# Drains between GpSimd's pieces, and a new order of the first tile's value units, in a macaron layer on eight cores

### What is the reference?

```python
x = x + 0.5 * ffn(layernorm(x), rhs)          # int8-rounded matmul, 1024 x 1024
x = x + attn(layernorm(x), ...)
x = x + 0.5 * ffn(layernorm(x), rhs)
# attn: q, k = x @ Wq, x @ Wk (512 wide);  v, g = x @ Wv, x @ Wg (1024 wide)
#       gk = log_sigmoid(x @ Wgk1 @ Wgk2 + bgk2) / 16
#       for each token:  h = h * exp(gk) + k v^T ;  o = (q * scale) h
#       o = rms_norm(o) * gnw * silu(g) ;  return o @ Wo
# x: 16384 x 1024, float32
```

### What does the change do?

GpSimd gets a drain (wait until its earlier instructions have written) between neighbouring pieces of 256 columns, and, in the splits of Wv and Wk, between neighbouring chunks. The first tile's two value units become one function: high by high for both halves, low by high for both halves, the second tile's transposes, then high by Wv's low part for both halves. VectorE takes the first tile's low part between the two steps of the second tile's residual, and ScalarE copies the second tile's high part before the first tile's values.

```diff
+    def pe_v_first(e):
+        ps = [unit(e, "v", 0, 0, h) for h in range(2)]
+        e.wait_ge(*at("a_uh", 0, 0))
+        for k, (x, lo) in enumerate(((UTH, 0), (UTL, 0), (UTH, 1))):
+            if k == 1:
+                e.wait_ge(*at("v_ul", 0, 0))
+            for h in range(2):
+                for dt in range(8):
+                    if h == 0 and k != 1:
+                        e.wait_ge(*at("g_wvl" if lo else "a_wvh", dt))
+                    c = lo * 8 * D + dt * D + h * 512
+                    ins = e.matmul(ps[h], x[:, dt * 256:dt * 256 + 128], WV[:, c:c + 512],
+                                   start=(k + dt == 0), stop=(k == 2 and dt == 7))
+                if k == 2:
+                    done(ins, "t_v", 0, 0, h)
+            if k == 1:
+                pe_u(e, 0, 1)
...
         for r in range(NP):
-            pe_v(e, r, 0, 0)
             if r == 0:
-                pe_u(e, 0, 1)
-                pe_v(e, r, 0, 1)
+                pe_v_first(e)
                 pe_z(e, r)
...
         dve_u(e, 0, 0)
-        dve_apply(e, 0, 1)
+        dve_f1(e, 0, 1)
         dve_ul(e, 0, 0)
+        dve_x2(e, 0, 1)
         dve_u(e, 0, 1)
...
         for r in range(NP):
-            act_v(e, r, 0, 0)
             if r == 0:
                 act_uh(e, 0, 1)
+                act_v(e, r, 0, 0)
                 act_v(e, r, 0, 1)
...
-    def pieces(n):
-        return [slice(i, i + 256) for i in range(0, n, 256)]
+    def pieces(e, n):
+        for i in range(0, n, 256):
+            if i > 0:
+                e.drain()
+            yield slice(i, i + 256)
...
             hi, lo = WV[:, c * D:(c + 1) * D], WV[:, (8 + c) * D:(9 + c) * D]
-            for p in pieces(D):
+            if c > 0:
+                e.drain()
+            for p in pieces(e, D):
                 ins = e.tensor_tensor(lo[:, p], WVS[c][:, p], hi[:, p], ALU.subtract)
```

More of the change, by code:

```diff
@@ L368, in pe_v @@
             for dt in range(8):
-                if (r, il, h) == (0, 0, 0) and n < 16:
-                    e.wait_ge(*at("g_wvl" if lo else "a_wvh", dt))
                 c = lo * 8 * D + dt * D + h * 512
@@ L596, in tensor_body @@
             else:
+                pe_v(e, r, 0, 0)
                 pe_z(e, r)
@@ L1342, in gpsimd_body @@
             e.wait_ge(d_wk[c // 4], 16 * 4)
-            for p in pieces(KD):
+            if c > 0:
+                e.drain()
+            for p in pieces(e, KD):
                 ins = e.tensor_copy(WK[:, c * KD:(c + 1) * KD][:, p], WKS[c][:, p])
@@ L1373, in gpsimd_body @@
             if w == "wo":
-                for p in pieces(ncol):
+                for p in pieces(e, ncol):
                     ins = e.tensor_scalar(s[:, p], s[:, p], GNP[:, 0:1], 1.0, ALU.mult, op1=ALU.mult)
```

### What did one profiled run look like?

One profiled execution on the slowest core, in us unless ns is written; L12 is line 12 of the kernel. 1 busy time (PEld: TensorE's weight loads), 2 busy tenths in 40 slices (PEclk: granted clock), 3 DMA queues, 4 the chain that ended last, 5 costly groups with the idle time before them and its releaser, 6 DMA issues.

```text
span 1146.6 us, 22049 instructions; the slowest of 8 cores (1138.6 to 1146.6 us)
## 1 busy us (share of the span) xinstructions
PE 1078.6 (94%) x8499; PEld 698.8 (61%) x8572; DVE 662.0 (58%) x1082; ACT 322.4 (28%) x568; POOL 191.1 (17%) x334
## 2 busy tenths in 40 slices
PE   4778989999999999999899999999999999999997
PEld 3335555668668667757757847847858744444443
DVE  6866656635555555465464474474431467666667
ACT  4721313122432442442441441441441420000000
POOL 0698888810000000000000000000000000000000
PEclk9988989999999999999999999999999999999999
DMA  8614333312212312212222122041036323444442
GB/s 265 169 58 127 111 128 112 129 38 74 57 37 75 57 38 75 38 56 75 33 52 69 25 75 65 23 81 47 2 74 195 101 65 101 129 131 127 144 131 92
DMA packets 89334, 99.79 MB, mean 87 GB/s; under 512 B 66192, under 2 KB 66192, under 8 KB 89232
## 3 DMA queue, kind: packets, MB, share of 16 engines
q1 hardware_dynamic: 67824, 78.46, 24.5%
q0 software_dynamic: 4224, 14.68, 4.0%
q10 hardware_dynamic: 17184, 5.25, 2.4%
HBM read 53.81 MB, written 29.36 MB: 73 GB/s over the span
## 4 chain that ended last, share of the span: by engine, by line
PE 84%; DVE 6%; DMA 3%; issue 2%; DVEq 2%; ACT 2%; POOL 1%; ACTq 0%; SPq 0%; POOLq 0%
PE PS L372 18%; PE PS L419 17%; PE PS L435 15%; PE PS L554 14%; PE PS L345 6%; PE PS L575 4%; DMA UTH<-BC 2%; PE PS L403 2%; PE PS L484 1%; PE PS L503 1%; PE PS L524 1%; PE PS L535 1%; PE PS L448 1%; DVE BC L858 1%; PE PS L511 1%
## 5 line engine op out<-in xcount | busy, mean ns | idle before, releaser
L372 PE MATMUL PS<-WV,UTH 128*128 128x512 bf16 x682 | 162.3, 387 | 16.7 <-DMA UTH<-BC 10.4
L554 PE MATMUL PS<-WV,WQ 128*128 128x512 bf16 x752 | 167.1, 379 | 1.1 <-issue 0.3
L554 PEld LDWEIGHTS PS<-WV,WQ 128*128 128x128 bf16 x768 | 74.9, 98 | 90.7 <-issue 0.7
L435 PE MATMUL PS<-UTH,WG 128*128 128x256 bf16 x1024 | 129.2, 273 | 0.0
L372 PEld LDWEIGHTS PS<-WV,UTH 128*128 128x128 bf16 x704 | 67.0, 99 | 99.6 <-issue 28.6
L1406 POOL TENSOR_SCALAR HBD<-HS,PAR 128x256 f32<-128x256 f32 x32 | 17.9, 572 | 652.8 <-PE PS L511 534.4
L435 PEld LDWEIGHTS PS<-UTH,WG 128*128 128x128 bf16 x1024 | 97.5, 98 | 18.7 <-issue 5.9
L419 PE MATMUL PS<-UTH,WK 128*128 128x256 bf16 x704 | 88.5, 274 | 0.0
L372 PE MATMUL PS<-WV,UTL 128*128 128x512 bf16 x339 | 84.7, 387 | 0.7
L345 PE MATMUL PS<-WF,UQT 128*128 128x512 bf16 x305 | 72.0, 388 | 9.8 <-ACT VS L1106 5.2
L419 PEld LDWEIGHTS PS<-UTH,WK 128*128 128x128 bf16 x704 | 69.4, 99 | 12.3 <-issue 0.6
(11 more groups left out here) (199 smaller groups left out, 1624.7 us busy)
## 6 DMA issues: line engine op xcount, KB each, us to landing
XS<-x SPq DMA_DIRECT2D x20, 512.0 KB, 4.3
x2s<-XS SPq DMA_DIRECT2D x16, 512.0 KB, 3.3
os<-OFS SPq DMA_DIRECT2D x16, 512.0 KB, 2.9
WQ<-os SPq DMA_DIRECT2D x16, 512.0 KB, 6.0
WK<-x2s SPq DMA_DIRECT2D x16, 512.0 KB, 4.8
y<-WK SPq DMA_DIRECT2D x15, 512.0 KB, 2.6
WG<-wf SPq DMA_DIRECT2D x8, 512.0 KB, 14.6
WQ<-wv SPq DMA_DIRECT2D x4, 512.0 KB, 18.6
```

Source lines behind the costliest of these rows:

```text
L372: ins = e.matmul(ps, x[:, dt * 256 + il * 128:dt * 256 + (il + 1) * 128], WV[:, c:c + 512], start=(n == 0), stop=(n == 23))
L435: ins = e.matmul(ps[:, m * 256:(m + 1) * 256], WG[:, c:c + 128], x[:, dt * 256:(dt + 1) * 256], start=(n == 0), stop=(n == 23))
L554: ins = e.matmul(ps, OT[t % 4][:, b:b + 128], WV[:, c:c + 512], start=(n == 0), stop=(n == 23))
```

### How fast was the old version?

| | |
|---|---|
| median time of 3 runs | 1143.99 us (1143.67 to 1144.4) |
| the profiled execution's own time | 1148.13 us |
| its span on the slowest core (core 4) | 1146.6 us |
| spans of the 8 cores | 1138.6 to 1146.6 us |
| TensorE (matmul) busy in the span | 1078.6 us (94%) |
| VectorE busy | 662.0 us (58%) |
| ScalarE busy | 322.4 us (28%) |
| GpSimd busy | 191.1 us (17%) |

### Faster or slower?

Run time went up by 4.7%.

The change makes the kernel slower: 1197.19 us median (1196.74 to 1197.94) against 1143.83 us, ratio 1.0467 with a 95% interval of 1.0449 to 1.0486, or 53.4 us. The profiled execution of after took 1197.61 us, its slowest core (core 4) 1196.1 us. All ratios here, those of the experiments too, leave out executions in which a die ran at a lowered clock; of one experiment, the new order alone, that leaves two executions of four.

The account below looks back on a forecast made before the run. TensorE was taken to bound the kernel after the first round; about 9 us saved by VectorE, with TensorE following and Wo's delay just holding, gave 1135.0 us, between 1130.5 and 1141.0.

Parts of the forecast that it names:

- What bounds the kernel: After the first round waits run almost wholly on TensorE; gains or losses before round 1's first transposes reach the end undiminished.
- About 9 us less from VectorE and from the order: Before round 1: VectorE gains about 9 us, TensorE follows, and its first transposes start near 79 instead of 87.78 us.
- The drains let VectorE's subtraction in between GpSimd's pieces: Before round 1: VectorE's subtraction of 6.32 us gets in between GpSimd's pieces and loses another 4 to 5.5 us.
- Some 200 drains at 0.15 us delay Wo's last low part: GpSimd: Wo's last low part moves to about 261 us; the first gate unit starts near 263, ends by 268.
- The strongest way to a slower time: Main round 0: 200 drains cost 60 us, Wo ready at 292 us, stall over 14 us net; chance of slower 0.10.

Follow-up runs that it names:

- the new order alone: New order of value units and of VectorE's and ScalarE's work, no drains, plain copies for DMA transposes, against the kernel before: 1136.88 and 1140.46 us, ratio 0.9947.

### Why was the prediction wrong?

The main cause: **a drain on GpSimd waits not only until its earlier instructions have written, but also for the DMAs that GpSimd has issued.** In the loop that loads and splits Wq, Wg and Wo, 24 of the 136 drains stand first behind such an issue. Each waited 3.2 us on average, until the DMA had landed, where the others cost 0.16 to 0.20 us. The loads had been issued three chunks ahead to hide them; the drain made them waited for. The loop took 91 us longer, Wo's last low part was ready at 336.3 us instead of 231.7, and TensorE stood still for 70.1 us in the first main round: ScalarE's first gate copy overwrites a buffer in which GpSimd stages Wo, so it waits for that low part, and the copy of the turned keys that TensorE needs stands behind it in ScalarE's order.

Three runs show it (all with plain copies in place of the DMA transposes, where the kernel before takes 1142.22 us and the whole change 1194.24). Without drains in that loop the kernel took 1130.8 us. With one drain a chunk left, 24 of 136, it took 1174.3. With all drains kept and the DMAs issued by SyncE it took 1130.9 to 1132.4, and the drain behind a chunk's first piece cost 0.17 us. No run put the loop's drains alone into the kernel before, so their cost in the old order is not shown.

Point by point:

- *What bounds the kernel: TensorE nearly alone after round 0, so that what is won or lost early reaches the end.* Right. Before the stall the profiled core was 16.6 us ahead, the stall was 70.1 us, and the difference, 53.5 us, is close to the measured loss (53.4 us between the medians, 49.5 between the spans of the two profiled cores). With plain copies in place of the DMA transposes on both sides the stall was 65.4 us, the lead before it 13.3, and the difference of 52.1 stands against 52.0 measured.
- *About 9 us less from VectorE and from the order.* Right in kind, a little small. With the loop's drains out (and plain copies on both sides) the gain is 11.4 us. The transposes of round 1 start at 80.49 us (forecast: near 79), the second tile's low part at 65.13 (64.3), the value units end before 68.75 (69), and VectorE's subtraction for the next round's statistics, 6.32 us before, takes 0.75.
- *The drains let VectorE's subtraction in between GpSimd's pieces.* Borne out, but not needed on every core. With drains between GpSimd's pieces the subtraction took 0.75 to 0.77 us on all eight cores of every run that had them, all in the new order. In that order without any drain it took about 1 us on six cores, and 9.6 and 11.05 us on two, so a part of the gain is the order's.
- *Some 200 drains at 0.15 us delay Wo's last low part from 231.7 to about 261 us, which just holds.* This is the step that failed. The price was taken from GpSimd's wait for its own arithmetic result, and it is right for an ordinary drain (0.16 us in the trace). It was used for every drain, also for those with a DMA under way, and no row of the kernel before shows a drain there. Those 24 cost 76 us instead of the 3.6 us that the price gives. The 61 drains of the splits came nearer to it: the loop started 13 us later, where 61 at 0.15 us make 9.
- *The strongest way to a slower time: a drain costs 0.3 us, Wo comes at 292 us, 1158 us.* The place of the loss, the first gate copy and what stands behind it, was named rightly, the reason and the size were not: the drains are not evenly dearer. It was given a chance of 0.10, though the forecast left the first gate unit's copy only some 7 us of room.

How a DMA under way holds the drain can be read in three steps in the profile after: a gap of GpSimd put down to "issue", with no engine named; the DMA issue just ahead of it; and that DMA's landing, which falls about 0.25 us before the gap's end, whether the DMA takes 2.6 or 8.6 us.

### What carries over to other kernels?

Before a drain goes into a loop, look for what else the engine has under way. On GpSimd that includes the DMAs that it issued, so a drain behind a prefetch undoes the prefetch; have another engine issue the loads, or leave the drains out of that loop. And price a wait at each place where it will stand: the same instruction cost 0.17 and 7.25 us here, and its average told nothing about either.

### What did the runs show of the hardware that was not expected?

- A GpSimd drain ended 0.1 to 0.35 us behind the landing of the DMAs that GpSimd issued (they landed 2.6, 6.4 and 8.6 us after their issue in three chunks of Wo), and cost 0.17 us when SyncE had issued them, stores still under way included.
- A VectorE subtraction of one 128x1024 float32 tile, 0.75 us by itself, was held until a whole row of GpSimd pieces had ended: it took 6.32 us in the kernel before, and 11.05 us on one core of the new order without drains. There it started at 67.44 us, 0.4 us ahead of the first of Wk's sixteen low-part pieces but behind a row of copies, and ended 0.5 us behind the last. On another core of the same run it also started 0.4 us ahead of that row, at 65.69 us, and took 0.99 us. The Trainium skill, SBUF — State Buffer, section "Who interferes with whom", has VectorE in its two-port modes, which it says a `tensor_scalar` can enter (the subtraction is one; that it ran in such a mode is not shown), share a pair of ports with GpSimd: whoever issues first holds the pair for a whole instruction, and the other blocks. The trace fits a block better than a slowing down, since the held subtraction ended 0.5 us behind the row's end whether it had taken 6.32 or 11.05 us, but the block lasted over some ten to sixteen GpSimd instructions of about 0.63 us, not over one.
